# Moving the low halves of the second-layer down weights from VectorE to GpSimd in a two-layer gated block

## What was changed

VectorE no longer computes the low halves of layer 1's down weights. GpSimd computes halves 0 to 13 after its attention work and ahead of the first fetches of layer 1, and halves 14 and 15 behind the first four fetches. ScalarE's first eight copies of the high parts move from steps 12, 14, ... 26 of the hidden layer to steps 16, 18, ... 30; the other eight stay behind the exponential of `route`. The arithmetic is the same.

```diff
-        v_wl, p_au = [sem(f"v_wl{l}") for l in range(2)], sem("p_au")
+        v_wl, p_wl, p_au = sem("v_wl"), sem("p_wl"), sem("p_au")
...
                 def down_parts(c):
                     i, n = divmod(c, 2)
                     if c < 2 * E:
-                        e.wait_ge(v_wl[1], 2 * W2_ORDER.index(i) + n + 1)
+                        e.wait_ge(p_wl, 2 * W2_ORDER.index(i) + n + 1)
...
@@ VectorE
             for c in range(12, NC):
                 normed(c)
-            def w2_low(s):
-                e.wait_ge(a_wh[1], s + 1)
-                e.tensor_tensor(w2_half(s)[:, :, 1, :], w2_half(s, raw=True)[:, :, 1, :],
-                                w2_half(s)[:, :, 0, :].bitcast(F32), ALU.subtract).then_inc(v_wl[1], 1)
-
             partial(0)
             for c in range(12, NC):
                 grouped(c)
-            partial(1)
-            for s in range(3):
-                w2_low(s)
-            partial(2)
-            for s in range(3, 7):
-                w2_low(s)
-            partial(3)
+            for g in range(1, 4):
+                partial(g)
             e.wait_ge(t_lt, 4)
             route(1, rb2s, NT1, PB[7][:, 0:NC * E].rearrange("p (c e) -> p c e", e=E))
-            for s in range(7, 2 * E):
-                w2_low(s)
             experts(1, NT1, lambda c: None)
@@ ScalarE
                 e.activation(HR[m % 8], PB[m % 3], ACT.Silu, bias=rb1s[:, f:f + 1]).then_inc(a_hr, 1)
-                if 12 <= m < 28 and m % 2 == 0:
-                    w2_high(m // 2 - 6)
+                if m >= 16 and m % 2 == 0:
+                    w2_high(m // 2 - 8)
@@ GpSimd, experts
                 for i in range(4):
                     fetch(i)
+                if l == 1:
+                    w2_low(14)
+                    w2_low(15)
                 for i in range(nt):
                     give(i)
                     if i + 4 < nt:
                         fetch(i + 4)
+
+            def w2_low(s):
+                e.wait_ge(a_wh[1], s + 1)
+                e.tensor_tensor(w2_half(s)[:, :, 1, :], w2_half(s, raw=True)[:, :, 1, :],
+                                w2_half(s)[:, :, 0, :].bitcast(F32), ALU.subtract).then_inc(p_wl, 1)
...
@@ GpSimd, after attention
             power(rst[:, 12:NC], 11)

+            for s in range(14):
+                w2_low(s)
             e.wait_ge(d_res, 64)
             experts(1, NT1, xn1, out, compute_op=ALU.add)
```

More of the change, by code:

```diff
@@ L491, in down @@
                     y = PB[6 + i % 2][:, 0:D]
-                    e.wait_ge(v_wl[0], c + 1)
+                    e.wait_ge(v_wl, c + 1)
                     e.wait_ge(v_hl[0], c + 1)
@@ L942, in w2_low @@
                                     .rearrange("p (j n) -> p j n", j=4), W2P[c % 2][:, :, 0, :].bitcast(F32),
-                                    ALU.subtract).then_inc(v_wl[0], 1)
+                                    ALU.subtract).then_inc(v_wl, 1)
                 def halves(c):
@@ L1508, in load_down @@
                     if i >= 2:
-                        e.wait_ge(v_wl[0], 2 * (i - 2) + 2)
+                        e.wait_ge(v_wl, 2 * (i - 2) + 2)
                     e.dma_start(WS[i % 2][:, 4096:6144], w_down[row(i, P), :]).then_inc(d_down[i % 2], 16)
```

## The computation

```python
x = x + tanh(g_xattn[0]) * L0_xattn(layernorm(x), ctx_2048, ...)
x = x + tanh(g_ffn[0])   * L0_ffn(layernorm(x), ...)          # top 1 of 8
x = x + tanh(g_xattn[1]) * L1_xattn(ctx_2048, layernorm(x), ...)
x = x + tanh(g_ffn[1])   * L1_ffn(layernorm(x), ...)

def L1_ffn(x, rw1, rb1, rw2, rb2, w1, b1, w2, b2):            # EMB 256, HID 1024, E 8
    logits = silu(x @ rw1 + rb1) @ rw2 + rb2
    k_logits, k_index = top_k(logits, 2)
    k_prob = softmax(k_logits)
    out = 0
    for e in range(8):
        we = sum(where(k_index == e, k_prob, 0))
        out += we[:, None] * (silu(x @ w1[e] + b1[e]) @ w2[e] + b2[e])
    return out
```

## Where the time went without the edit

| | before |
|---|---|
| time, median of 3 runs | 1230.66 us |
| the profiled execution: its own time, its span | 1232.26 us, 1230.5 us |
| busy over the span: PE, PEld, DVE, ACT, POOL | 89%, 67%, 65%, 43%, 40% |
| 900 to 927 us (end of the hidden layer, start of routing): PE, DVE, ACT, POOL busy | 21.19, 11.03, 12.59, 0.00 us; PE clock 0.91 |
| 927 to 948 us (routing and tables) | 7.85, 18.90, 5.98, 0.00 us; PE clock 0.50 |
| 948 to 960 us (first fetches, first tiles) | 6.87, 11.90, 4.17, 7.40 us; PE clock 0.66 |
| 960 to 1000 us (experts) | 40.00, 23.01, 15.18, 13.33 us; PE clock 1.00 |
| row fetch on POOL (L1366), mean of the 31 after 990 us | 1.008 us |

### Its profile

The page is one execution under the profiler, slowest core; times in us unless marked ns, Lnnn a source line. Parts: engine busy times, 40 slices in busy tenths (PEclk is TensorE's granted clock), DMA queues, the critical chain, the costliest instruction groups (busy, mean ns, idle before and its releaser), DMA issues.

```text
span 1230.5 us, 20677 instructions
## 1 busy us (share of the span) xinstructions
PE 1100.7 (89%) x7126; PEld 827.5 (67%) x7126; DVE 796.3 (65%) x1831; ACT 525.1 (43%) x1129; POOL 488.7 (40%) x499
## 2 busy tenths in 40 slices
PE   4965999999986789999999999999983999999995
PEld 3754999999974444545455555543762999899995
DVE  5675676766667876767667676845339655555653
ACT  4111344443320345556555556565542433333331
POOL 1151111111114266757576676667001334343442
PEclk9955999999997889999999999999995999999998
DMA  6144777888833000000000000000714567666663
GB/s 225 64 150 199 292 303 300 323 309 335 335 142 107 1 1 1 1 6 13 2 1 18 1 1 1 18 22 31 239 45 135 162 183 214 175 204 183 213 188 80
DMA packets 51218, 160.71 MB, mean 131 GB/s; under 512 B 7434, under 2 KB 36492, under 8 KB 40108
## 3 DMA queue, kind: packets, MB, share of 16 engines
q1 hardware_dynamic: 38590, 138.42, 31.1%
q0 software_dynamic: 10464, 18.36, 5.8%
q10 hardware_dynamic: 2062, 2.60, 0.7%
HBM read 142.97 MB, written 16.38 MB: 130 GB/s over the span
## 4 chain that ended last, share of the span: by engine, by line
PE 78%; DVE 12%; issue 3%; ACT 3%; DMA 2%; POOL 1%; SPq 1%; ACTq 0%; DVEq 0%; POOLq 0%
PE PQ L457 25%; PE PB L603 8%; PE PQ L588 7%; PE PB L484 6%; PE PB L570 5%; DVE Z L1042 4%; PE PB L593 4%; PE PB L333 4%; PE PB L503 3%; PE PB L483 3%; PE PQ L570 2%; PE PB L502 2%; PE PQ L644 1%; PE PQ L646 1%; PE PQ L645 1%
## 5 line engine op out<-in xcount | busy, mean ns | idle before, releaser
L1042 DVE TENSOR_REDUCE Z<-PB 128x1 f32<-128x402 f32 x319 | 172.1, 567 | 73.2 <-PE PB L570 71.9
L588 PE MATMUL PQ<-QS,KS 128*128 128x512 f32 x416 | 173.5, 432 | 3.4 <-ACT Z L1298 2.0
L457 PE MATMUL PQ<-Z,WS 128*128 128x128 f32 x1472 | 174.1, 277 | 0.5 <-ACT Z L1210 0.5
L457 PEld LDWEIGHTS PQ<-Z,WS 128*128 128x128 f32 x1472 | 172.6, 194 | 2.2 <-ACT Z L1210 0.9
L1225 ACT ACTIVATE Z<-PQ,W 128x128 f32<-128x128 f32 x312 | 89.2, 369 | 160.7 <-PE PQ L457 160.7
L457 PEld LDWEIGHTS PQ<-Z,W 128*128 128x128 f32 x1248 | 152.1, 193 | 7.0 <-issue 3.1
L457 PE MATMUL PQ<-Z,W 128*128 128x128 f32 x1248 | 153.4, 276 | 2.5 <-issue 2.0
L588 PEld LDWEIGHTS PQ<-QS,KS 128*128 128x128 f32 x416 | 77.1, 189 | 103.0 <-issue 67.5
L1298 ACT ACTIVATE Z<-PQ 128x512 f32<-128x512 f32 x208 | 109.8, 602 | 82.8 <-PE PQ L588 82.7
L1298 ACT ACTIVATE WS<-PQ 128x512 f32<-128x512 f32 x208 | 109.7, 603 | 82.6 <-PE PQ L588 82.5
L570 PE MATMUL PB<-KS,QS 128*128 128x402 f32 x319 | 119.2, 383 | 15.7 <-DVE Z L1042 6.6
(11 more groups left out here) (306 smaller groups left out, 2076.3 us busy)
## 6 DMA issues: line engine op xcount, KB each, us to landing
WS<-in_w SPq DMA_DIRECT2D x23, 2048.0 KB, 7.9
W<-in_w SPq DMA_DIRECT2D x39, 1028.0 KB, 5.2
WS<-in_w SPq DMA_DIRECT2D x23, 1024.0 KB, 7.4
W2G<-in_w SPq DMA_DIRECT2D x8, 1024.0 KB, 9.4
xn<-WS SPq DMA_DIRECT2D x32, 128.0 KB, 1.8
X<-in_x SPq DMA_DIRECT2D x4, 512.0 KB, 11.8
WS<-yd SPq DMA_DIRECT2D x4, 512.0 KB, 5.3
out<-X SPq DMA_DIRECT2D x4, 512.0 KB, 2.8
```

Source lines behind the costliest of these rows:

```text
L457: t = e.matmul(bank[:, j * P:j * P + P], w[:, k, o:o + P], FXT[i % 2][:, k * P:k * P + P], start=k == 0, stop=k == 1)
L588: e.matmul(PB[g % 3], KS[:, 4 * (n % 2) + hh, kc * P:kc * P + P], QS[n % 2][:, hh, :], start=True, stop=True).then_inc(t_s, 1)
L1042: e.tensor_reduce(MP[j % 2][:, i:i + 1], PB[bank_of["pc", r]][:, 0:PIECE], AX.X, ALU.max).then_inc(v_pc, 1)
```

## Expected

The prediction took a VectorE chain (layer 1's routing, tables, first split, first down matmul) to set the end: 1230.7 - 1.3 + 0.3 + 12 = about 1241.7 us. It predicted 1241.5 us, range 1233 to 1246.

## On the chip

Change in run time: +0.9%.

The changed kernel took 1242.22 us, the median of 6 runs (1239.08 to 1245.86), beside 1229.95 us for the kernel before (median of 6, 1228.85 to 1234.63). The ratio is 1.009, with a 95% interval of 1.0064 to 1.0114: 8 to 14 us slower.

What follows compares the result with a forecast made beforehand.

Steps and rivals of the forecast that it cites:

- VectorE's subtractions hide behind the first tile: Behind layer 1's routing: VectorE's nine subtractions, 10.3 us, hide almost fully behind row fetch, transpose, up matmul and first SiLU.
- GpSimd's price: On GpSimd: one 128x1024 subtraction should take about 2.4 us, judged from a 128x128 subtraction (0.46) and a 128x512 addition (1.28).
- The alternation: During layer 1's routing: VectorE operations on SBUF operands take turns with six GpSimd subtractions (14.3 us), delaying routing about 12 us.
- The gain that did not come: Ahead of the first tile: freeing VectorE gains 1.3 us, 0.7 behind the first SiLU and perhaps 0.6 from a shorter fetch.
- The last two subtractions: Behind layer 1's first fetches on GpSimd: they meet the first splits for 0.5 us at most.
- The copies moved on ScalarE: Under the router's matmuls: weight copies moved later on ScalarE may hold the last SiLU by 0.3 us.

## Review

### Why the prediction was right, and which of its terms were not

**The main cause.** Six of the low-half subtractions moved to GpSimd (2.3 us each, 13.9 us together) run in the middle of the second layer's routing, a chain of short VectorE operations that everything behind waits for. While GpSimd had such work, each VectorE operation whose inputs all lay in SBUF waited for the GpSimd instruction under way: five operations of 0.17 to 0.19 us took 2.23 to 2.27, and a sixth 0.76. Those with an input in PSUM did not wait. From the exponential to the tables the chain took 33.33 us instead of 22.71. These 10.6 us are most of the loss: the two profiled spans differ by 10.0 us, the medians by 12.3. With the last eight halves computed on VectorE behind the routing again, the chain took 22.73 us and the kernel 1228.44 us, a ratio of 0.9986 (0.9959 to 1.0013) to the kernel before. With all sixteen left on GpSimd but none during the routing, the chain took 22.72 us. That shows the cause.

**VectorE's subtractions hide behind the first tile.** The prediction held that the 10.3 us behind the routing were nearly free, since fetch, transpose, up matmul and SiLU take as long. Right: with eight of them put back there (9.16 us), VectorE was done and waited 1.24 us for the SiLU.

**GpSimd's price.** 2.4 us for one subtraction was worked out from a smaller one and an addition; the trace shows a median of 2.372:

```profile
L1381 POOL TENSOR_TENSOR W2F<-W2G,W2F x16: 2339/2372/2398, 887.3 to 962.3; 128x1024 fp32r<-128x1024 f32 x16
```

**The alternation.** The prediction read it from a few stretched operations in the attention stage. Cutting the six subtractions into twelve of half the size left the delay at 10.3 us, with eleven waits of 0.7 to 1.0 us in place of six of 0.6 to 2.1. This shows that the engines take turns and that GpSimd's total work sets the price. The size was somewhat off. The prediction put 14.3 us of GpSimd work, less six short operations and about 2 us of other work, at 12 us; with short operations of 0.2 us its own terms give about 11. Measured were 10.6: beside the six subtractions, 13.9 us in all, the routing advanced by 3.3 us of its own. The first wait, 2.04 us, cost only 1.67, since the scan behind it was waiting for a matmul anyway.

**The gain that did not come.** The prediction counted 1.3 us for a VectorE that is free ahead of the first tile: 0.7 us behind the SiLU and 0.6 from a shorter fetch. This step failed. From the tables to the first down matmul it took 11.40 us after and 11.02 before.

- The split did follow the SiLU's start sooner (0.65 us instead of 1.26), but TensorE had the next tile's up matmuls to do meanwhile, and in the kernel before it waited only 0.18 us for the split. Where GpSimd only wrote six of the halves, VectorE was just as free, the up matmuls were about as fast as before (3.27 us) and the stretch took 10.78 us: a gain of 0.24, not 1.3.
- The fetch instruction, 0.56 us shorter, brought no row sooner: the transpose began 4.20 us after its start instead of 3.98.
- The first up matmuls took 3.78 us instead of 3.23, at a mean granted clock of 0.51 against 0.61; the clock had been 0.50 in the 33 us before them. The kernel with VectorE's subtractions put back also had the 3.78 us, so the slower matmuls are no effect of the longer routing.

That the total was met so closely is partly luck: the missing 1.3 us and the 1.4 us less in the routing about cancel.

**The last two subtractions.** The prediction let them meet the first splits for 0.5 us at most. They ended at 964.69 us, and the first split began at 964.99 and took its usual 0.29: nothing.

**The copies moved on ScalarE.** Forecast at 0.3 us. The last two SiLUs of the hidden layer started 1.53 us apart instead of 1.37, and TensorE waited 0.94 us for the last one instead of 0.78: 0.16 us. From the first SiLU of the hidden layer to the end of the exponential, with eight subtractions moved to GpSimd there, it took 63.05 us after and 62.82 before.

**A later place on GpSimd.** With the routing left alone and the last eight subtractions behind the fetches, the kernel was still slower by a ratio of 1.0045 (1.003 to 1.0059), since a split of the hidden values was then stretched to between 1.78 and 3.31 us in each of six tiles, and TensorE waited 4.8 us for them.

**The shared ports.** The Trainium skill, page "SBUF — State Buffer", section "Who interferes with whom", states that VectorE and GpSimd share one pair of SBUF ports under an exclusive lock held for a whole instruction, that a VectorE operation with two SBUF inputs collides only with GpSimd instructions that read SBUF, and that its copies, casts and scalar operations in a mode with both ports collide with GpSimd too. The traces agree with the waits: beside subtractions both kinds waited about 2.1 us, and beside instructions that only wrote, the two-input ones took 0.17 to 0.19 us, while the cast and the scalar operations waited up to 0.8. Which mode an operation ran in is not in the traces.

**Left open.** From the first down matmul to the end it took 3.0 us longer in the profile of the changed kernel (274.4 against 271.4). In the one kernel with a routing as long (subtractions in half pieces) it took 273.6; with six halves only written it took 269.3, and with eight put back on VectorE 270.5. These are single executions, and the medians show no such surplus throughout: the kernel with half pieces lost 9.4 us with a routing 10.3 us longer. Of the 3.0 us, 1.2 are the transfer ahead of the last write-back (4.93 us against 3.70). Whether the long routing has a part in it is not shown.

### What to carry to other kernels

Work moved to GpSimd is not off VectorE's path if GpSimd reads SBUF while VectorE's inputs lie there too: look at what VectorE does in the same microseconds. A chain of short dependent operations is a bad neighbour, since each pays for up to a whole GpSimd instruction, and pieces of half the size did not help here (10.3 us against 10.6). Before taking work off a busy engine, check by who ends the wait behind it whether it is on the path at all: TensorE had waited 0.18 us for the 10 us of VectorE time that were freed here.

### What the runs showed that was not expected

VectorE's subtractions also stretch GpSimd's indirect fetches: the first four took 1.66 to 1.97 us beside them and 0.94 to 1.11 without, in the changed kernel as in the three others that had none there. It did not bring the first row later: the transpose began 3.98 and 4.23 us after the first fetch's start in the two kernels with them, and 4.05 to 4.20 in the four without.

What GpSimd does to VectorE depends on whether it reads: six instructions that only wrote 128x1024, at 0.95 us each, cost the routing 2.2 us, and two-input operations beside them did not wait at all.
